# Attention entry: the second half's transposes move ahead of weight products, and sixteen filler matmuls go

### What is the reference?

```python
x = x + 0.5 * ffn(layernorm(x))      # 2 shared + 16 routed experts, top 2, gelu
x = x + attn(layernorm(x))           # x: 1024 tokens x 256, float32
x = x + 0.5 * ffn(layernorm(x))      # same weights

def attn(x):                         # 16 heads, latent width 64
    c_Q, c_KV = x @ W_DQ.T, x @ W_DKV.T
    q = concat(heads(c_Q @ W_UQ.T), rope(heads(c_Q @ W_QR.T)))   # 128 + 64
    k = concat(heads(c_KV @ W_UK.T), rope(x @ W_KR.T))           # rope part shared by heads
    v = heads(c_KV @ W_UV.T)
    p = softmax(causal(clip(q @ k.T, -80, 80)) / sqrt(192))
    return merge(p @ v) @ W_O.T
```

### Which lines change?

On TensorE, `norm_T(1, HT, NT)` now stands right behind `project(0)` and ahead of `make_b(1)`, and `warm` with its wait is gone from this place. On ScalarE, `take_b(1)` moves behind the second half's casts. On VectorE, the second half's low parts come ahead of the low part of the queries' input. The other two uses of `warm` stay.

```diff
--- before.py
+++ after.py
@@ -546,11 +546,9 @@
                 norm_T(1, 0, HT)
                 pe.wait_ge(kvq_split, 1)
                 project(0)
+                norm_T(1, HT, NT)
                 pe.wait_ge(fs[0]["x_done"], in_x(NU))
                 make_b(1)
-                pe.wait_ge(alo_ready, 2)
-                warm(WARM, ps[2][:, 1, 0:P])
-                norm_T(1, HT, NT)
 
                 pe.wait_ge(ln[1]["xlo_ready"], NT)
                 pe.wait_ge(staged, 1)
@@ -756,11 +754,11 @@
                 take_b(0)
                 norm_hi(1, 0)
                 queries_high(0)
-                take_b(1)
                 sc.wait_ge(alo_ready, 2)
                 sc.wait_ge(qr_split, 3)
                 stage(0, 0)
                 norm_hi(1, 1)
+                take_b(1)
                 keys_high(0)
                 high(0, 0, 0)
                 high(1, 1, 0)
@@ -974,8 +972,8 @@
                 normalise_tokens(1, 1)
                 ve.wait_ge(tables, 32)
                 keys(0)
+                norm_low(1, HT, NT)
                 queries_low(0)
-                norm_low(1, HT, NT)
 
                 def unit(u, j, main=ps[3][:, 0, :], swapped=ps[3][:, 1, :]):
```

### What did one profiled run look like?

The page is one execution under the profiler, slowest core; times in us unless marked ns, Lnnn a source line. Parts: engine busy times, 40 slices in busy tenths (PEclk is TensorE's granted clock), DMA queues, the critical chain, the costliest instruction groups (busy, mean ns, idle before and its releaser), DMA issues.

```text
span 564.6 us, 8873 instructions
## 1 busy us (share of the span) xinstructions
PE 522.8 (93%) x2860; PEld 379.3 (67%) x2860; DVE 480.2 (85%) x1003; ACT 223.1 (40%) x343; POOL 104.6 (19%) x95
## 2 busy tenths in 40 slices
PE   5689999997878999999999999999979988999996
PEld 5379999996655555555555554555548877999995
DVE  7668899989767999999999999999784549899987
ACT  2343444442225544444444445353400345444442
POOL 4553535310110000000000000000070005353410
PEclk9698999999898999999999999999989999999999
DMA  8902121000000000000000000000040001122002
GB/s 270 393 0 57 38 56 37 0 2 1 2 0 1 1 0 2 1 0 0 0 0 0 0 0 0 0 0 2 0 131 20 1 1 38 38 56 56 0 0 77
DMA packets 9098, 18.05 MB, mean 32 GB/s; under 512 B 1264, under 2 KB 3312, under 8 KB 8944
## 3 DMA queue, kind: packets, MB, share of 16 engines
q1 hardware_dynamic: 8784, 17.70, 9.6%
q10 hardware_dynamic: 288, 0.02, 0.0%
HBM read 16.67 MB, written 1.05 MB: 31 GB/s over the span
## 4 chain that ended last, share of the span: by engine, by line
PE 47%; DVE 16%; issue 6%; ACT 2%; DVEq 1%; ACTq 0%
PE ps L225 11%; PE ps L226 9%; PE ps L227 9%; PE ps L533 7%; PE ps L636 5%; DVE psum_acc L1040 2%; DVE pr L1015 2%; PE ps L510 2%; PE ps L541 2%; DVE pr L1019 1%; DVE qu L1000 1%; DVE qu L986 1%; DVE qt__86 L993 1%; DVE x L905 1%; ACT pr L747 1%
## 5 line engine op out<-in xcount | busy, mean ns | idle before, releaser
L747 ACT ACTIVATE pr<-ps 128x1024 f32<-128x1024 f32 (+1 forms) x96 | 77.6, 810 | 125.6 <-PE ps L227 124.8
L905 DVE SCALAR_TENSOR_TENSOR x<-ps,g_now,x 128x256 f32<-128x256 f32 x256 | 105.9, 475 | 17.6 <-PE ps L227 17.5
L308 POOL TENSOR_TENSOR w_hi<-w_raw,ones 128x512 fp32r<-128x512 f32 x36 | 38.8, 1077 | 377.7 <-DMA w_raw<-in_ffn 245.7
L225 PE MATMUL ps<-w_hi,m_hi 128*128 128x256 f32 x288 | 81.6, 283 | 5.8 <-DVE m_lo L911 5.8
L533 PE MATMUL ps<-pr,vv 128*64 128x512 f32 (+3 forms) x384 | 83.0, 513 | 0.1
L227 PE MATMUL ps<-w_hi,m_lo 128*128 128x256 f32 x288 | 81.7, 284 | 0.0
L226 PE MATMUL ps<-w_lo,m_hi 128*128 128x256 f32 x288 | 81.6, 283 | 0.0
L225 PE MATMUL ps<-q_hi,kk_hi 128*128 128x512 f32 (+1 forms) x192 | 73.0, 380 | 3.5 <-DVE qt__86 L993 1.2
L225 PEld LDWEIGHTS ps<-q_hi,kk_hi 128*128 128x128 f32 x192 | 36.2, 189 | 50.2 <-issue 26.5
L682 ACT CAST m_hi<-mm 128x512 fp32r<-128x512 f32 x72 | 44.8, 622 | 59.1 <-PE ps L227 58.9
L226 PE MATMUL ps<-q_lo,kk_hi 128*128 128x512 f32 (+1 forms) x192 | 66.8, 348 | 0.0
(11 more groups left out here) (117 smaller groups left out, 765.9 us busy)
## 6 DMA issues: line engine op xcount, KB each, us to landing
w_raw<-in_ffn SPq DMA_DIRECT2D x36, 256.0 KB, 2.7
wo<-in_wo SPq DMA_DIRECT2D x1, 2048.0 KB, 13.5
x<-in_x SPq DMA_DIRECT2D x8, 128.0 KB, 2.6
out<-x SPq DMA_DIRECT2D x8, 128.0 KB, 1.8
uq<-in_uq SPq DMA_DIRECT2D x1, 512.0 KB, 5.8
uk<-in_uk SPq DMA_DIRECT2D x1, 512.0 KB, 6.7
qr<-in_qr SPq DMA_DIRECT2D x1, 512.0 KB, 7.5
qs<-in_qs SPq DMA_DIRECT2D x1, 512.0 KB, 8.3
```

Source lines behind the costliest of these rows:

```text
L225: nc.tensor.matmul(o, ah, bh, start=start, stop=False, skip_group_check=True)
L308: nc.gpsimd.tensor_tensor(w_hi[:, slot, :], w_raw[:, slot, :], ones[:, 0:1].to_broadcast([P, EW]), ALU.mult).then_inc(w_cut[f], 1)
L747: nc.scalar.activation(pr[:, s % NPB, :, 0:w], ps[s % 2][:, :, 0:w], ACT.Exp, scale=SCALE).then_inc(exp_done, 1)
L905: nc.vector.scalar_tensor_tensor(out=x[:, t, :], in0=unit_out(m, b), scalar=0.5 if j is None else g_now[:, t, j:j + 1], in1=x[:, t, :], op ...
```

### How fast was the old version?

| | |
|---|---|
| timed runs | 564.73, 566.25, 566.51 us (median 566.25) |
| the profiled execution: own time / span | 566.3 us / 564.6 us |
| mean granted TensorE clock | 0.979 |
| PE busy | 522.8 us (93%) |
| DVE busy | 480.2 us (85%) |
| ACT busy | 223.1 us (40%) |
| POOL busy | 104.6 us (19%) |
| chain that ended last | PE 47%, DVE 16%, issue 6%, ACT 2% of the span |

### Faster or slower?

The kernel now needs 0.52% less time.

The changed kernel took 562.65 us (median of 20 runs) where the kernel before took 565.88 us beside it (20 runs): ratio 0.9948, 95% interval 0.993 to 0.9966, about 3 us faster. The profiled execution took 563.41 us with a span of 561.6 us.

The account below looks back on a forecast made before the run. The prediction took one serial path from first projection to first query unit as the bound: 566.25 us less 3.1 gives about 563.1, moved to 563.5 by two chances in five of a 1.7 us clock loss; range 561.9 to 566.0.

Parts of the forecast that it names:

- 3.1 us off the path: Serial path from first projection to first query unit: 3.1 us leave it, giving 563.1 us before the clock is counted.
- The step that everything behind the hand-over keeps the gain: Behind the first query unit: everything is serial through TensorE, so it keeps the 3.1 us.
- the casts of the second half wait for ScalarE's staging copy: Second half's casts: query cast ends at 151.40, staging copy takes 0.84, so tile 4 is cast near 152.3 instead of 156.69.
- the weight product, no longer the low parts, sets the first unit: First query unit: low parts would allow 154.9 us, but the weight product behind the transposes holds TensorE until 156.2.
- ScalarE's copy of that product: ScalarE: second evacuation of the weight product (1.01 us) moves to about 157.3 us and should just meet the second projection.
- the first unit was put at 156.2 us: First query unit: transposes end near 154.0, then 1.95 us of weight product and a gap of 0.2.
- TensorE was busy before the unit only with the product and the filler: TensorE before the first unit in the old kernel: only the weight product (1.95 us) and filler matmuls (3.84 us).
- two chances in five for a slow clock stretch of 1.7 us on the first units: New units: without filler TensorE idles and one slow stretch gives back 1.7 us; two chances in five, likeliest figure 563.5.
- The way to the slower side: Clock falls three times (under weight product, units, attention loop), 1.7 us each, giving 568.2 us; slower was given 0.09.

### Why was the prediction right, and where its terms were off?

The main cause of the 3 us: the serial stretch from the last matmul of the first projection to the first query unit (called the hand-over) fell from 8.94 to 5.32 us, because the 3.84 us of filler matmuls no longer stand in it and ScalarE stages its weights before it takes out the second weight product. "Old orders" are those of the kernel before on all engines, "new orders" those of the changed kernel. Three kernels show it. Without filler, and with only ScalarE's move, the hand-over was 5.31 us and the ratio to the kernel before 0.994, that of the whole change (0.9948). With the old orders and the filler off the path (eight matmuls of it in an idle gap) the hand-over was 6.61 us and the ratio 0.9954, so 2.3 of the 3.6 us go with the filler and 1.3 with ScalarE's move. With all new orders and the filler put back the hand-over was 7.74 us and the ratio 0.9997; its mean clock was lower too (0.9747), and at an equal 0.979 it was 1.1 us faster than before (3 runs), as its hand-over says. For the changed kernel itself the difference at 0.979 is 3.2 to 3.6 us, by the set of runs of the kernel before that it is held against.

- The forecast was 563.5 us and 3.1 us off the path; 562.65 us were measured, and 3.6 off the path. The step that everything behind the hand-over keeps the gain held: at the first attention scores the lead was still 3.61 us. The path and its order of events were right: the casts of the second half wait for ScalarE's staging copy (152.3 predicted, 152.14 measured), the transposes end at 154.0 (154.0), and the weight product, no longer the low parts, sets the first unit. ScalarE's copy of that product, moved behind the casts, ended at 156.94 us and delayed nothing: the second projection began at 157.31.
- Mis-sized: the first unit was put at 156.2 us and came at 155.81. The prediction added a gap of 0.2 us and a product of 1.95 behind the transposes' end; in fact the product started at 153.94 without a gap, and the unit 1.87 us later. That is most of the 0.5 us between 3.1 and 3.6. The prediction also said that TensorE was busy before the unit only with the product and the filler; the second half's transposes, 0.60 and 0.74 us, belong to it.
- Mis-sized: two chances in five for a slow clock stretch of 1.7 us on the first units. That product is 0.7 us, which added to 563.1 gives 563.8; the forecast of 563.5 took in only 0.4. No trace with the new orders shows such a stretch there, and the mean granted clock stayed (0.9797 before, 0.9796 after), so the term was worth nothing. The price of one stretch was about right: the one near 177 us in the kernel before cost 1.6 us. The fear itself had a case in the old orders. With the filler alone taken out, the clock was 0.54 and 0.50 under the last transposes and the first units, the mean over the runs fell to 0.9725, and the time stayed at 565.95 us although the hand-over was 2.0 us shorter. In the traced execution 1.1 of these 2.0 us were left at the first scores, and 0.4 behind another, longer slow stretch at 171 to 177 us. With eight filler matmuls put into the idle gap of that same order, off the path, the clock was 1.00 there, the mean 0.9807 and the ratio 0.9954. In the new orders the same eight matmuls in the gap changed nothing (ratio 0.9948 with them and without).
- What the prediction left unsaid: which part carries the gain. TensorE's new order, the headline of the change, is not needed for it. With the weight product ahead of the transposes again the hand-over was 6.13 us and the ratio 0.9933 (7 runs, at a slightly higher mean clock of 0.9813), and with VectorE in its old order too the hand-over was 5.31 us and the ratio 0.994. TensorE's order only decides what hides VectorE's last subtraction: with the product first and VectorE in its new order, the unit waited 0.7 us for it.
- The way to the slower side, three slow stretches at 1.7 us each, did not occur. Single runs of the changed kernel did get that slow (568.48 us at a mean clock of 0.967), as did single runs of the kernel before (three of 29 at 569.6 us and above).

The Trainium skill ("TensorE: Matmul & The Clock Gate", Part 1: The HAM clock gate) says that the monitor behind the clock is free-running and doesn't start with the kernel, and that one kernel meets a different number of slow matmuls from run to run. The runs here agree in that one kernel's mean clock varies from run to run, between 0.967 and 0.985 for the changed kernel, and its time with it: it took 560.9 us at 0.985, 562.7 at 0.979 and 565.1 at 0.976.

What stays open: why the new orders keep their clock with 1.95 us of idle TensorE in them, while the old ones without filler, with 2.08, lost theirs in the traced execution. It can't be what follows the gap. The clock had fallen when the gap ended: the four transposes right behind it took 1.09 us, and 0.74 in the changed kernel. Where the slow stretches fall is not set by the order alone either. One near 171 to 180 us shows in the traces of the kernel before and of four of the seven others, and not in that of the changed kernel. Only one execution of each kernel was traced.

### What carries over to other kernels?

Filler matmuls that stand on a serial path lengthen it by whatever no other engine's work covers (sixteen of 3.84 us by 2.3 us in the old orders, 8.94 against 6.61), so look for the idle gap that the other engines leave on TensorE anyway and put them there, or nowhere: the same order with sixteen on the path, none, and eight in the gap had hand-overs of 8.9, 6.9 and 6.6 us and ratios of 1, 0.9987 and 0.9954. In a hand-over between engines, look first at what stands ahead of the awaited work on the helping engine: with the filler gone, one copy of 1.01 us that nothing in this stretch waits for, moved behind the casts that it does wait for, did as much as reordering three engines (5.31 and 5.32 us). When the gain is half a per cent, compare durations between two events of the same stretch, and sort the timed runs by their granted clock before reading a median.

### What did the runs show of the hardware?

- Taking work off TensorE in a waiting stretch can slow the work behind it: the same pair of 512-column matmuls took 0.73 us in the changed kernel, and 1.22 us in the traced execution of the kernel with the filler alone out, at a granted clock of 0.50 (1.2 GHz), which had come down from 1.00 by the end of an idle gap of 2.08 us. The same gap was 1.95 us in the changed kernel, and the clock stayed at 1.00.
- A slow stretch can follow sparse work without any long gap: the kernel before ran at 0.54 at 177 to 180 us, after a window (174 to 177 us) in which TensorE was busy 2.40 of 3 us; its longest gap between 165 and 177 us was 1.20 us. The stretch cost 1.6 us (4.17 against 2.60 from one product to the next). In the changed kernel the same work came 3.5 us earlier and met none in the traced execution, but with eight filler matmuls put into its idle gap it came as early and met one (4.19 us).
- More filler is no more clock: with sixteen on the path and the new orders the mean clock was 0.9747, with eight in the gap 0.977, with none 0.9796.
